# A new order of the work ahead of a recurrence, and one projection moved into the join

### Which function is being tuned?

```python
ctrl = hidden @ W_ctrl + b_ctrl      # update gate, angles, candidate, q, k, v, alpha, beta, output gate
q = heads(_dwconv_silu(q_in, qconv_w)); k = heads(_dwconv_silu(k_in, kconv_w)); v = heads(_dwconv_silu(v_in, vconv_w))
q = q * rsqrt(sum(q * q, -1) + 1e-12);  k = k * rsqrt(sum(k * k, -1) + 1e-12)
cos_a, sin_a = cos(ang_in), sin(ang_in)
alpha, beta = sigmoid(a_in), sigmoid(be_in)
def step(carry, x):
    vec, St = carry
    ...                                       # the rotated vector state
    pred = einsum('bhij,bhi->bhj', St, kt)
    S_new = at * St + bt * (kt[..., :, None] * (vt - pred)[..., None, :])
    read = einsum('bhij,bhi->bhj', S_new, qt)
m = rmsnorm(reads); vread = rmsnorm(vec_states)
out = (concatenate([m, vread]) @ W_out + b_out) * sigmoid(og_in)
```

### Which lines change?

The convolutions go in the order keys, values, queries. POOL takes over the rounding of the angles, the two scaled sines, the four cosine parts and the squares of the queries; the keys' lengths are taken in two halves. The gate bias is put into PSUM by a product with a row of ones, and ACT's Tanh reads PSUM itself; the gate products are issued in runs of 6, 4, 6 and 16 steps. The query re-layout comes last. In the join one unit's projection takes the place of a projection of the vector states, which goes behind the loop; the product with the gate goes ahead of two reads, and two squares ahead of two scalings. The core of the diff:

```diff
-    PV_AT = {26: 0, 28: 1, 29: 2}
+    PV_AT = {26: 0, 28: 1}
+    PROJECT_AT = {29: 0}
...
-            def squared_lengths():
-                pool.wait_ge(sq_ready, NG)
-                sq = key_squares.rearrange("p (m i) -> p m i", i=HD)
+            def squared_lengths(g0, g1):
+                pool.wait_ge(sq_ready, g1)
+                m = slice(g0 * SB * HP, g1 * SB * HP)
+                sq = key_squares.rearrange("p (m i) -> p m i", i=HD)[:, m, :]
                 step(pool.tensor_tensor(sq[:, :, 0:4], sq[:, :, 0:4], sq[:, :, 4:8], ALU.add))
                 step(pool.tensor_tensor(sq[:, :, 0:2], sq[:, :, 0:2], sq[:, :, 2:4], ALU.add))
-                pool.tensor_tensor(nstd, sq[:, :, 0], sq[:, :, 1], ALU.add).then_inc(len_ready, 1)
+                return pool.tensor_tensor(nstd[:, m], sq[:, :, 0], sq[:, :, 1], ALU.add)
+
+            def squared_queries(b):
+
+                half = slice(b * S, (b + 1) * S)
+                pool.wait_ge(post_ready, 2 * B + 1 + b)
+                pool.tensor_tensor(query_squares[:, half], post[2][:, half], post[2][:, half], ALU.mult).then_inc(sq_ready, 1)
+
+            def cosine(n):
+
+                return pool.tensor_scalar(cos_part[n], cosp, n2wblk[:, n:n + 1], wblk[:, n:n + 1], ALU.mult, ALU.add)
+
+            def sine(i):
+
+                return pool.tensor_scalar(mpl[:, 0, i, :], sinp, nwblk[:, 2 * i + 1:2 * i + 2], None, ALU.mult)
 
             def plane_summed(i):
 
-                pool.wait_ge(sincos, 4)
-                pool.wait_ge(cos_ready, 4 + i)
...
+            pool.wait_ge(pa_ev, 2)
+            step(pool.tensor_scalar(kp, angp, 1.0 / TWO_PI, ROUND, ALU.mult, ALU.add))
+            pool.tensor_scalar(kp, kp, ROUND, None, ALU.subtract).then_inc(ang_red, 1)
             pool.wait_ge(sincos, 2)
-            pool.tensor_tensor(cosp, cosp, cosp, ALU.mult).then_inc(cos_ready, 1)
-            squared_lengths()
+            step(pool.tensor_tensor(cosp, cosp, cosp, ALU.mult))
+            cosine(1).then_inc(cos_ready, 1)
+            cosine(3).then_inc(cos_ready, 1)
+            squared_lengths(0, 2)
+            sine(0)
+            sine(1)
+            cosine(0)
+            step(cosine(2))
+            plane_summed(0)
+            squared_lengths(2, NG).then_inc(len_ready, 1)
...
+            squared_queries(0)
...
-                    dve.wait_ge(pa_ev, 2)
-                    step(dve.tensor_scalar(kp, angp, 1.0 / TWO_PI, ROUND, ALU.mult, ALU.add))
-                    step(dve.tensor_scalar(kp, kp, ROUND, None, ALU.subtract))
+                    dve.wait_ge(ang_red, 1)
                     step(dve.scalar_tensor_tensor(out=angp, in0=kp, scalar=-TWO_PI_HI, in1=angp, op0=ALU.mult, op1=ALU.add))
                     step(dve.scalar_tensor_tensor(out=angp, in0=kp, scalar=-TWO_PI_LO, in1=angp, op0=ALU.mult, op1=ALU.add))
                     dve.tensor_scalar(angp, angp, PI_DOWN, -PI_DOWN, ALU.min, ALU.max).then_inc(ang_red, 1)
             turn_plane(1)
-            dve.wait_ge(pd_mm, 4)
-            for q in range(HS):
-                for k in range(2):
-                    half = part_rows(k)
-                    o = dve.tensor_tensor(abraw[part_rows(q), k * C // 2:(k + 1) * C // 2, :].rearrange("p t (n h) -> p t n h", n=2),
-                                          PS[half, 6, :].rearrange("p (t n q h) -> p q t n h", n=2, q=HS, h=HP)[:, q, :, :, :],
-                                          abbias[half, q, :].rearrange("p (n h) -> p n h", n=2).unsqueeze(1)
-                                          .to_broadcast([DP, C // 2, 2, HP]), ALU.add)
-            o.then_inc(pd_ev, 1)
...
+            product = gated(0)
             reads(2)
             reads(3)
-            result(0, gated(0))
+            result(0, product)
...
+            act.wait_ge(ang_red, 2)
             act.activation(cosp, angp, ACT.Sin, scale=0.5).then_inc(sincos, 1)
             act.activation(sinp, angp, ACT.Sin).then_inc(sincos, 1)
+            chunked(0, Kc, 0)
+            silu(2)
             chunked(0, Kc, 1)
-            act.wait_ge(sincos, 2)
-            for i in range(2):
-                act.activation(mpl[:, 0, i, :], sinp, ACT.Copy, scale=nwblk[:, 2 * i + 1:2 * i + 2]).then_inc(sincos, 1)
             conv_input(2, 0)
             conv_input(2, 1)
-            silu(2)
             chunked(0, Kc, 2)
             conv_input(2, 2)
             conv_input(2, 3)
             silu(3)
             chunked(0, Kc, 3)
-            act.wait_ge(cos_ready, 1)
-            for n in (1, 3):
-                w = slice(n, n + 1)
-                act.activation(cos_part[n], cosp, ACT.Identity, bias=wblk[:, w], scale=n2wblk[:, w]).then_inc(cos_ready, 1)
             silu(4)
+            key_lengths()
+            value(0)
             silu(5)
-            act.wait_ge(pd_ev, 4)
-            act.activation(ab[:, :, :], abraw[:, :, :], ACT.Tanh, scale=0.5).then_inc(ab_ready, 1)
-
-            def key_lengths():
-                act.wait_ge(len_ready, 1)
-                act.activation(nstd, nstd, ACT.Sqrt, bias=eps_kq[:, 0:1]).then_inc(len_ready, 1)
-
-            def value(g):
-
-                act.activation(Vc[:, g * SB:(g + 1) * SB, :, :].rearrange("p t h i -> p (t h i)"), bank(), ACT.Copy).then_inc(pa_ev, 1)
-
-            key_lengths()
-            chunked(1, Qc, 0)
-            value(0)
+            act.wait_ge(pd_mm, 4)
+            for q in range(HS):
+                for s in range(2):
+                    o = act.activation(ab[part_rows(q), s * C // 2:(s + 1) * C // 2, :].rearrange("p t (n h) -> p t n h", n=2),
+                                       PS[part_rows(s), 6, :].rearrange("p (t n q h) -> p q t n h", n=2, q=HS, h=HP)[:, q, :, :, :],
+                                       ACT.Tanh, scale=0.5)
+            o.then_inc(ab_ready, 1)
...
-            for n in range(1, NG - 1):
-                vec_out(n)
+            vec_out(1)
             squares(2)
-            vec_out(NG - 1)
             squares(3)
+            vec_out(2)
             roots(2)
+            vec_out(3)
...
-            alpha_beta(range(0, 10))
+            alpha_beta(range(0, 6))
             conv_input(1, 2)
             conv_input(1, 3)
             chunks(0, (0, 1))
-            pe.wait_ge(pa_ev, 2)
-            idle_products(6, 0)
+            alpha_beta(range(6, 10))
             conv_input(2, 0)
             conv_input(2, 1)
             chunks(0, (2,))
             conv_input(2, 2)
             conv_input(2, 3)
             chunks(0, (3,))
-            alpha_beta(range(10, C))
+            alpha_beta(range(10, 16))
             chunks(1, (0,))
-            chunks(2, (0,))
-            chunks(1, range(1, NG))
+            alpha_beta(range(16, C))
...
+            logits2(0)
+            logits2(1)
+            chunks(1, (1,))
+            logits2(2)
+            logits2(3)
+            pe.wait_ge(conv_done, 3 * B)
             plane(OFF[2], 2)
-            for g in range(NG):
-                logits2(g)
-            chunks(2, (1,))
+            chunks(2, range(NG))
...
+                if c in PROJECT_AT:
+                    project(PROJECT_AT[c])
...
+            project_v(2)
             project_v(3)
-            project(0)
```

More of the change, by code:

```diff
@@ L143, in build @@
     QUERY_EPS_AT = 4
-    SQUARES_OF_Q = 2
     VEC_AT = 8
@@ L147, in build @@
     VPER = 4
-    JOBS = (("angles0", 7), ("angles1", 0), ("k0", 1), ("k1", 7), ("k2", 0), ("k3", 1), ("q0", 7), ("v0", 1), ("q1", 0), ("q2", 6),
-            ("q3", 1), ("cand00", 4), ("cand01", 5), ("v1", 6), ("cand10", 4), ("cand11", 5), ("v2", 6), ("u00", 4), ("u01", 5),
+    JOBS = (("angles0", 7), ("angles1", 0), ("k0", 1), ("k1", 7), ("k2", 0), ("k3", 1), ("v0", 7), ("v1", 0), ("cand00", 4), ("cand01", 5),
+            ("q0", 6), ("q1", 0), ("q2", 4), ("q3", 5), ("cand10", 4), ("cand11", 5), ("v2", 6), ("u00", 4), ("u01", 5),
             ("v3", 6), ("u10", 4), ("u11", 5))
@@ L259, in build @@
         pbias = sb("pbias", [P, 5])
-        abbias = sb("abbias", [P, HS, 2 * HP])
+        abbias = sb("abbias", [P, 2 * H])
         ogbias = sb("ogbias", [P, D])
@@ L306, in build @@
         u = [W1s[:, n * U:(n + 1) * U] for n in range(4)] + [W2s[:, n * U:(n + 1) * U] for n in range(4)]
-        post = [u[4], u[5], u[6]]
+        post = [u[4], u[6], u[5]]
         key_squares, query_squares = u[7], u[4]
@@ L586, in conv_part @@
             def conv_part():
-                for n, w in enumerate("kqv"):
+                for n, w in ((0, "k"), (2, "q"), (1, "v")):
                     load(taps[:, n, :], ins[f"L1_attn_{w}conv_w"][:, :])
@@ L612, in matrix_part @@
                     a = OFF[6 + n] + q * HP
-                    load(abbias[:, q, n * HP:(n + 1) * HP], b_ctrl[a:a + HP].partition_broadcast(P))
+                    load(abbias[:, n * H + q * HP:n * H + (q + 1) * HP], b_ctrl[a:a + HP].partition_broadcast(P))
             def clear(l, n):
@@ L864, in _ @@
             binv = abraw[:, :, 0:HP]
```

(98 more changed lines are left out.)

### What does the profiler show before the change?

How to read it: one execution, slowest core, us unless ns; L and a number is a source line. 1 busy time by engine, 2 the same in 40 slices (tenths; PEclk the granted TensorE clock), 3 DMA queues, 4 the chain that set the end, 5 groups by cost and what they waited for, 6 DMA issues and landing times.

```text
span 620.2 us, 14542 instructions
## 1 busy us (share of the span) xinstructions
PE 570.1 (92%) x4722; PEld 489.4 (79%) x4722; DVE 458.4 (74%) x1367; ACT 426.9 (69%) x1033; POOL 369.5 (60%) x395
## 2 busy tenths in 40 slices
PE   7999999999999999989999799998976987799996
PEld 7888999589994999949998558966745755587885
DVE  8644568856777557875311889899999999998946
ACT  3375668546675467645677479899888898896443
POOL 5563057700575024744546413686999999998974
PEclk9899999999999999979999989978879899999999
DMA  8965752146421663125321200000000000000002
GB/s 283 329 230 87 190 81 67 53 52 173 83 60 51 91 155 67 54 54 77 72 59 43 71 0 2 1 2 2 0 1 1 1 2 1 1 2 2 2 3 68
DMA packets 104124, 39.86 MB, mean 64 GB/s; under 512 B 85907, under 2 KB 96179, under 8 KB 103923
## 3 DMA queue, kind: packets, MB, share of 16 engines
q1 hardware_dynamic: 98018, 29.34, 21.3%
q0 software_dynamic: 4480, 9.30, 4.4%
q10 hardware_dynamic: 1552, 0.30, 0.2%
HBM read 20.32 MB, written 18.59 MB: 63 GB/s over the span
## 4 chain that ended last, share of the span: by engine, by line
PE 53%; DVE 27%; issue 8%; ACT 7%; DMA 2%; POOL 2%; SPq 0%; DVEq 0%; POOLq 0%; ACTq 0%
PE PS L2396 18%; PE PS L2381 17%; DVE PS L1558 3%; DVE PS L1550 3%; DVE W1s L1586 3%; DVE PS L1553 2%; PE PS L2296 2%; DVE W2s L1434 2%; DVE W1s L1579 2%; ACT W1s L1994 1%; PE PS L2763 1%; PE PS L2593 1%; PE PS L2512 1%; PE PS L2648 1%; DMA sorted_x<-xrow,pos 1%
## 5 line engine op out<-in xcount | busy, mean ns | idle before, releaser
L776 POOL DMA_INDIRECT sorted_x<-xrow,pos x93 | 90.2, 970 | 127.4 <-DVE pos L1249 99.7
L2396 PE MATMUL PS<-W2s,wide 128*128 x992 | 139.3, 284 | 0.0
L2381 PE MATMUL PS<-wide,swt 128*128 128x128 f32 x992 | 131.7, 276 | 0.9 <-DVE wide L1314 0.9
L2396 PEld LDWEIGHTS PS<-W2s,wide 128*128 128x128 f32 x992 | 126.7, 191 | 0.5
L2381 PEld LDWEIGHTS PS<-wide,swt 128*128 128x128 f32 x992 | 120.9, 192 | 1.3 <-DVE swt L1308 1.3
L1774 ACT ACTIVATE wide<-PS 128x512 f32<-128x512 f32 x124 | 73.1, 590 | 40.9 <-PE PS L2381 39.7
L1782 ACT ACTIVATE xrow<-PS,tags 128x144 f32<-128x144 f32 (+1 forms) x124 | 46.9, 378 | 41.6 <-PE PS L2396 38.9
L894 POOL TENSOR_TENSOR W1s<-W1s,kT 128x1024 f32<-128x1024 f32 x21 | 50.0, 2387 | 8.2 <-DVE W1s L1581 7.0
L1994 ACT ACTIVATE W1s<-W1s,ab 128x128 f32<-128x128 f32 x168 | 51.3, 396 | 4.8 <-DVE W1s L1581 4.4
L1317 DVE STREAM_TRANSPOSE wide<-wide 128x128 f32<-128x128 f32 x116 | 33.5, 301 | 26.1 <-DMA wide<-sorted_x 25.3
L781 POOL DMA_INDIRECT results<-xrow,pos x31 | 31.2, 1005 | 35.8 <-ACT xrow L1782 24.2
(11 more groups left out here) (434 smaller groups left out, 1316.8 us busy)
## 6 DMA issues: line engine op xcount, KB each, us to landing
wide<-sorted_x SPq DMA_DIRECT2D x224, 32.0 KB
sorted_x<-wide SPq DMA_DIRECT2D x9, 520.0 KB, 3.3
W1s<-in_L_ffn_W_dram SPq DMA_DIRECT2D x1, 4096.0 KB, 21.2
sorted_x<-wide SPq DMA_DIRECT2D x1, 2015.0 KB, 11.6
sorted_x<-xrow,pos POOLq DMA_INDIRECT x109, 3.6
sorted_x<-wide SPq DMA_DIRECT2D x3, 455.0 KB, 3.7
xres<-in_L_attn_x_dram SPq DMA_DIRECT2D x4, 256.0 KB, 4.4
xrow<-results SPq DMA_DIRECT2D x4, 256.0 KB, 4.0
```

What stands on the lines that cost most here:

```text
L776: pool.indirect_dma_start(xs_dram[l + 1][:, :], bass.IndirectOffsetOnAxis(ap=pos[:, t:t + 1], axis=0), xrow[:, t % NR, 0:XW], None).then_i ...
L2381: m = pe.matmul(PS[:, 2 + n, f * P:(f + 1) * P], w1st[:, (c - 1) % WB, f * P:(f + 1) * P], xring[:, (c - 1) % R, :], start=True, stop=True)
L2396: m = pe.matmul(PS[:, 4 + n, 0:w], hTs[:, n, f * P:(f + 1) * P], W2s[:, f * YW:f * YW + (E - 1) * NF + w][:, bass.ds(w2, w)], start=(f == ...
```

### What were the times without the change?

| | us |
|---|---|
| time, median of 3 runs (range) | 621.38 (621.33 to 622.24) |
| the profiled execution | 621.92 |
| its span | 620.2 |
| DVE busy | 458.4 (74%) |
| PE busy | 570.1 (92%) |
| ACT busy | 426.9 (69%) |
| POOL busy | 369.5 (60%) |

### What was predicted before the run?

The recurrence waits for the scaled keys; POOL's lengths come 5 us later and ACT's queue follows, putting the first step at 403.3 against 396.7, +6.6 us all on the path. Recurrence and join count nothing: 628.0 us, range 621.5 to 630.5.

### What happened to the run time?

New time over old: 1.0050, so close to no change.

The changed kernel took 626.03 us (median of 19 runs, 623.49 to 631.44) against 622.97 us for the kernel before (19 runs, 620.94 to 625.48). The ratio is 1.0050, with a 95% interval of 1.0029 to 1.0072, which is 3.1 us (1.8 to 4.5) more. The profiled execution took 627.45 us with a span of 625.7 us; the page before has 620.2 us.

A forecast was written before the change was run, and what follows sets the result against it.

The forecast's parts named there:

- The sines' end: Ahead of the recurrence: two roundings of the angles overlap the first convolutions, so the sines end near 372.2 instead of 375.04.
- POOL's chain: On POOL, square through second half of lengths: 22.2 us, with six tensor-scalars at 1.9; lengths ready near 394.4, 5 us later.
- ACT's queue: Before the recurrence: last Silu and Tanh queue behind the lengths' root; first step at 403.3 against 396.7, +6.6 us.
- In the recurrence I count nothing: In the recurrence: DVE keeps its work, merely regrouped, so no change in time was counted.
- In the join I count nothing: In the join: moved product saves about 1 us of TensorE, gate product delays reads by 0.6 us; nothing counted.
- strongest way to the other side: Ahead of the recurrence: POOL's tensor-scalars cost half, start as early as 394, time 618.5 us; faster by over 0.2%: 0.2.

### Why was the prediction right on the direction and the mechanism, and too large?

**The main cause.** The changed kernel is 3.1 us slower, and most of that is because the second half of the keys' lengths stands on POOL behind two sines, two cosine parts and a sum. The recurrence, which needs the lengths' root, starts 3.9 us late. Moving only those lengths ahead of the last two cosine parts and the sum, with all work kept, brought the time from 1.0050 to 1.0003 of the kernel before, which is 2.9 us, and the first step 4.6 us forward. The same move with the old join in both kernels brought it from 1.0057 to 1.0017, which is 2.5 us. That last kernel starts its recurrence 0.9 us earlier than the kernel before and is still not faster, so the rest of the new order may cost about 1 us of its own; its interval (0.9995 to 1.0038) doesn't say.

**The sines' end: right number, wrong reason.** The prediction let the two roundings of the angles overlap the first convolutions on POOL, so that ACT's sines would end at 372.2 instead of 375.04. They ended at 372.14. But the second rounding took 2.78 us on POOL against 0.69 on DVE, and DVE stood idle for 1.88 us until it was done, so the reduced angles were ready only 0.6 us earlier (370.09 against 370.67). The other 2.3 us came from ACT's order. In the kernel before ACT did two copies of the re-layout first and began the sines at 373.04; in the changed kernel it began them at 370.13, as soon as the angles were there. That the number came out was luck.

**POOL's chain: right, by errors that cancelled.** The prediction summed 22.2 us from the sines' end to the lengths and put them at 394.4; the trace has 21.6 us and 393.86. Its price for a tensor-scalar of 1024 columns, 1.9 us, fits none of them: the four cosine parts took 1.19 us each, the two sines 2.85 us each, 10.4 us in all against 11.3 forecast. The sum of planes took 3.32 us instead of 2.4 and the first addition of the second half of the lengths 2.15 instead of 1.3, while DVE was in products with two SBUF operands. Gaps, forecast at 1.2 us, were about 0.5.

**ACT's queue: right mechanism, oversized term.** The prediction had root, second table load, Silu and Tanh one behind the other, and from the lengths to the first step 8.9 us. It was 6.7 us. The first table load, counted at 1.3 us, was done while ACT waited for the lengths; the gate scaling took 0.62 us and not 1.04; beta product and first keys together took 0.96 us and not 1.2, as the product is now cut to the steps that need it. So the first step, forecast at 403.3 us against 396.7, came at 400.54 against 396.76, and this term, 2.2 us too large, is most of why the forecast of 6.6 us more was twice the 3.1 us measured. With Silu and Tanh put ahead of the root on ACT, and the lengths as late as ever, the first step came 2.9 us sooner, so this queue is where most of the lateness becomes a late start. Of these 2.9 us only 1.1 was left at the last step of that profile, and the time came to 1.0020 (0.9993 to 1.0047).

**"In the recurrence I count nothing": nearly.** The two early steps that hold the selection work took 13.95 us together against 14.31 before, 0.4 us less. This goes with the late start: in the variants of the changed kernel in which the recurrence started earlier, DVE waited for ACT in the first of the two, and the pair took 14.1 to 16.2 us. A further 0.85 us of the 1.2 us that the recurrence gained in the profiles lies in two steps (5.14 and 5.39 us before, 4.84 after). In the kernel before the granted clock was 0.60 and 0.72 of full speed just ahead of those steps (430 to 440), and in the changed kernel it was 1.00 from 434 on. A combination of the early lengths with the old join had the clock at 0.66 there and lost 2.5 us in the recurrence against its twin with the new join, so that gain is not put down to the change.

**"In the join I count nothing": too kind.** The projection inside the join only takes the place of another of the same 1.16 us, which goes into the tail. The new join alone, in the kernel before, cost 1.2 us (0.2 to 2.2); with the old join put back into the changed kernel the time did not fall (1.0057 against 1.0050). It costs something between nothing and 2 us; the profiles' tails are longer by 0.4 to 1.7 us, part of it at a lower clock. Which of its three edits does it was not tried.

The sum by the runs: 3.9 us late start, 0.4 us back in the steps, 0.6 us in the tail of the changed kernel's own profile, 4.1 us together, against 3.1 measured (1.8 to 4.5). The terms come from one profile of each kernel, in which the clock moved the join alone by 2 us, so the sum is no closer than that. The prediction's strongest way to the other side was tensor-scalars at half the price, near 0.95 us; the cosine parts went some of the way to it at 1.19 us, and the sines at 2.85 us took it back.

### What carries over to other kernels?

When work is handed to an engine off the critical path, place the one result that the path waits for ahead of it in that engine's queue. Here the same instructions in another order were worth 4.6 us at the start of the recurrence. In an engine's queue, don't put an instruction whose input may be late ahead of ones whose inputs are ready: 2.9 us of the 3.9 us of late start was that. An earlier start can bring the next wait to light: of those 2.9 us, 1.1 was left at the end of the recurrence. Price an operation on POOL from a row of the same form, free of a neighbour on DVE; a row of half the size that had run beside a DVE product gave 1.9 us for what took 1.19 and 2.85.

### What did the runs show of the hardware?

- **The form of a tensor-scalar on POOL.** At 128x1024 in fp32, multiply and add took 1.04 us with constants and 1.12 to 1.20 us with a multiplier read per partition. Multiply alone took 2.85 us, subtract alone 2.78 us, subtract with add 3.65 us. Giving the lone multiply an addition of zero cut it by 1.7 us.
- **POOL and DVE slow each other.** In the changed kernel DVE's two products with two SBUF operands, at start, duration:

```profile
386.98 1.27 DVE L1477 SCALAR_TENSOR_TENSOR wide<-dist,wblk,W1s 128x1024 f32<-128x1024 f32 x1
388.29 3.26 DVE L1477 SCALAR_TENSOR_TENSOR wide<-dist,wblk,retT 128x1024 f32<-128x1024 f32 x1
```

The second took 3.26 us while POOL's sum (387.14 to 390.46) took 3.32 us instead of 2.38 and the addition behind it 2.15 instead of 1.29. The sizes are those of taking turns. The sum is 0.94 us longer, and it overlaps the first product for 1.11 us; the second product is 1.98 us longer and overlaps the sum for 2.17; the addition is 0.86 us longer and overlaps the second product for 1.01. While the convolutions ran, which read one operand from PSUM, POOL's cosine parts kept 1.19 us. The gate scaling of 512 columns was such a case in the kernel before: it took 1.04 us beside a DVE product of that kind, and 0.62 us alone in the changed kernel. The Trainium skill, "SBUF — State Buffer", section "Who interferes with whom", says that a DVE instruction with two SBUF inputs contends with a GpSimd instruction that reads SBUF, and that one with at most one SBUF input outside the two-port modes does not. The rows agree with both halves of that.
- **TensorE's clock.** In 5 us stretches of the join it fell from 1.00 to between 0.61 and 0.87 in five profiles of eight, one of three with the old join and four of five with the new. In the recurrence it fell to 0.60 in the kernel before, and to 0.66 in the kernel with the early lengths and the old join. Its two levels are 1.2 and 2.4 GHz, so these are stretches with time at both. In each of the five PE had been busy for 4.9 to 5.0 of the 5 us before; so it had been in the three where the clock stayed at 1.00. In the changed kernel's profile the join took 2.1 us more than with the old join at a clock of 1.00. That is as large as most differences told here, and is why the traces are compared at the start of the recurrence.
